# A state-space block with experts on one core: dt kept in PSUM, two sums moved from TensorE to GpSimd, new places

**Trace summary.** One profiled execution on the slowest core, in us unless ns is written; L12 is line 12 of the kernel. 1 busy time (PEld: TensorE's weight loads), 2 busy tenths in 40 slices (PEclk: granted clock), 3 DMA queues, 4 the chain that ended last, 5 costly groups with the idle time before them and its releaser, 6 DMA issues.

```text
span 528.3 us, 6695 instructions
## 1 busy us (share of the span) xinstructions
PE 462.1 (87%) x1786; PEld 267.0 (51%) x1786; DVE 432.6 (82%) x819; ACT 363.8 (69%) x625; POOL 359.0 (68%) x406
## 2 busy tenths in 40 slices
PE   3609648778999899989999899979998899999997
PEld 3206534455445554665556554654565546644543
DVE  2387898998989989997899799979999998754442
ACT  4495585679668965897579957896679655346542
POOL 2528978975899669965998489966996897410000
PEclk9958986988999999997999899999999999999999
DMA  6192686554245524644455534563454442000000
GB/s 199 48 335 87 207 253 262 197 187 160 105 157 202 157 105 159 180 159 156 133 184 175 180 119 160 168 184 119 146 198 136 162 167 87 20 2 0 21 0 20
DMA packets 32329, 75.26 MB, mean 142 GB/s; under 512 B 3268, under 2 KB 15508, under 8 KB 32292
## 3 DMA queue, kind: packets, MB, share of 16 engines
q1 hardware_dynamic: 31916, 74.81, 43.6%
q10 hardware_dynamic: 376, 0.03, 0.1%
HBM read 72.16 MB, written 2.62 MB: 142 GB/s over the span
## 4 chain that ended last, share of the span: by engine, by line
PE 47%; ACT 13%; issue 5%; POOL 5%; DVE 4%; DVEq 0%; POOLq 0%; ACTq 0%
PE y_bank L942 14%; ACT decay L681 8%; PE x_bank L856 4%; PE r_bank L930 4%; PE p_bank L910 3%; PE p_bank L918 3%; PE p_bank L914 3%; PE p_bank L911 3%; PE p_bank L920 3%; PE p_bank L919 3%; PE misc L869 3%; POOL hc L561 2%; ACT work L689 1%; DVE work L1177 1%; POOL acc L565 1%
## 5 line engine op out<-in xcount | busy, mean ns | idle before, releaser
L942 PE MATMUL y_bank<-work,w_sb 128*128 128x512 f32 (+1 forms) x208 | 113.5, 634 | 0.0
L561 POOL TENSOR_TENSOR hc<-h_s,c_all 128x512 f32<-128x512 f32 x77 | 99.2, 1288 | 13.3 <-DVE h_s L1168 13.3
L565 POOL TENSOR_TENSOR acc<-acc,hc 128x512 f32<-128x512 f32 x77 | 100.1, 1300 | 6.0
L1177 DVE SCALAR_TENSOR_TENSOR work<-p_bank,vec,work 128x512 f32<-128x512 f32 (+1 forms) x104 | 76.7, 737 | 28.0 <-ACT work L689 26.7
L689 ACT ACTIVATE work<-p_bank,vec 128x512 f32<-128x512 f32 (+1 forms) x104 | 70.5, 678 | 36.6 <-PE p_bank L914 36.6
L1157 DVE TENSOR_TENSOR in_bank<-u_bank,b_all 128x512 f32<-128x512 f32 x128 | 88.4, 691 | 2.0
L705 ACT ACTIVATE work<-work 128x512 f32<-128x512 f32 (+1 forms) x104 | 62.8, 625 | 36.3 <-DVE work L1186 20.6
L681 ACT ACTIVATE decay<-dt_sb,a_neg 128x512 f32<-128x512 f32 x128 | 81.1, 710 | 7.1 <-DVE dt_sb L1095 7.0
L1168 DVE TENSOR_TENSOR_SCAN h_s<-decay,carry,in_bank 128x512 f32<-128x512 f32 x64 | 81.6, 1275 | 1.1
L1168 DVE TENSOR_TENSOR_SCAN h_s<-decay,in_bank 128x512 f32<-128x512 f32 x64 | 77.7, 1214 | 4.3 <-POOL acc L556 3.3
L556 POOL TENSOR_TENSOR acc<-h_s,c_all 128x512 f32<-128x512 f32 x51 | 65.2, 1279 | 12.6 <-DVE h_s L1168 10.5
(11 more groups left out here) (155 smaller groups left out, 698.2 us busy)
## 6 DMA issues: line engine op xcount, KB each, us to landing
b_all<-bc_scratch SPq DMA_DIRECT2D x64, 512.0 KB, 4.7
c_all<-bc_scratch SPq DMA_DIRECT2D x64, 512.0 KB, 4.1
x_sb<-in_L_attn_x_dram SPq DMA_DIRECT2D x8, 256.0 KB, 4.5
out_dram<-v SPq DMA_DIRECT2D x8, 256.0 KB, 2.4
work<-in_L_ffn_w_dram SPq DMA_DIRECT2D x2, 704.0 KB, 5.2
w_sb<-in_L_ffn_w_dram SPq DMA_DIRECT2D x1, 704.0 KB, 8.3
bc_scratch<-bc_rows SPq DMA_DIRECT2D x8, 64.0 KB, 4.2
decay<-in_L_wmod_dram SPq DMA_DIRECT2D x1, 384.0 KB, 3.5
```

Of the source, the lines that this page charges most:

```text
L561: pool.tensor_tensor(hc[:, t % 2, :], h, c_all[:, slot(k, n), :], ALU.mult).then_inc(cmul, 1)
L565: pool.tensor_tensor(a, a, hc[:, t % 2, :], ALU.add).then_inc(acc_step, 1)
L942: pe.matmul(y_bank[:, :], w2_sb[0:m, j, :], hg[0:m, slot_of(k, q), :], start=first, stop=last)\
L1177: dve.scalar_tensor_tensor(z_sb[0:m, g % ZRING, :], p1_bank[0:m, :], vec[0:m, B1 + j:B1 + j + 1], u3[0:m, g % 2, :], ALU.add, ALU.mult).th ...
```

**Timings so far.**

| | before |
|---|---|
| median of three (lowest, highest) | 527.5 us (527.45, 530.47) |
| profiled execution: time, span | 530.1 us, 528.3 us |
| TensorE busy, granted clock | 462.1 us (87%), 0.948 |
| VectorE busy | 432.6 us (82%) |
| ScalarE busy | 363.8 us (69%) |
| GpSimd busy | 359.0 us (68%) |
| GpSimd acc add L565, 128x512 f32 | x77, mean 1300 ns |
| chain that ended last | PE 47%; ACT 13%; issue 5%; POOL 5%; DVE 4% |

**Task.**

```
mod = (silu(c) @ wmod): sa, ca, ga, sb, cb, gb per batch     # ga, gb kept away from 0
h  = layernorm(x) * (1 + ca) + sa                             # x: 4 x 1024 x 128, float32
xc = silu(conv1d(h, 4 taps, per feature) + conv_b)
dt = softplus(xc @ xdt_w.T @ dt_w.T + dt_b);  B = xc @ b_w.T;  C = xc @ c_w.T
h_t[d,n] = exp(dt*A[d,n]) * h_{t-1}[d,n] + dt*B[n]*xc[d]      # 16 states, over time
y  = sum_n h_t[d,n]*C[n] + D*xc                               # D*xc: the skip term
x  = x + ga * y                                               # "x2"
h  = layernorm(x) * (1 + cb) + sb
r  = softmax(h @ gate.T); the two best of 8 by r + gate_b keep their weight r
e_i(h) = silu((h@w1+b1) * (h@w3+b3)) @ w2 + b2                # hidden 176, 8 experts and a shared one
x  = x + gb * (sum_i r_i e_i(h) + shared(h))                  # out
```

**Change tried.**

- 1+exp and dt are written into misc in place of one_e (which goes) and of dt_sb; ScalarE copies dt to dt_sb ahead of the decays, and u is taken from misc.
- For all chunks but the first, ScalarE scales xc by D in place once u is made, and GpSimd adds it to the sum that begins at state 12. The first chunk keeps the transposed add.
- The output is transposed in y_bank with no x2; ScalarE copies it to v2, and GpSimd adds x2 there. For the last two chunks VectorE adds x2 from y_bank directly.
- All places are laid anew (most of those lines are left out here), POOL_LAG goes from 5 to 6, the Silu table load from place 2 to 10 and MOMENTS from 4 to 3.

```diff
+SKIP_GROUP = 3
-SCAN = dict(decay_end=1, gates=5, x2_start=19)
-SUMS = (24, 24, 31, 31, 35)
+SCAN = dict(decay_end=7, skip=13, gates=13, x2_start=23)
+SUMS = (23, 25, 27, 31, 33)
-HEAD = dict(x2_stats=4, x2_out=6, xn2=8, xn2_t=9, ... route_t=31, route_out=32, weight=34, bias=32, out_1=57,
-            out_sum=60, out_2=62)
+HEAD = dict(x2_stats=3, x2_out=5, xn2=7, xn2_t=10, ... route_t=31, route_out=32, weight=34, bias=32, out_1=57,
+            out_sum=58, out_2=60, out_add=62)
...
@@ GpSimd: product(k, n)
                     pool.tensor_tensor(a, h, c_all[:, slot(k, n), :], ALU.mult).then_inc(cmul, 1)
+                    if k and i == SKIP_GROUP:
+                        pool.wait_ge(cmul, NS * k + n + 1)
+                        pool.wait_ge(skip_ready, k)
+                        pool.tensor_tensor(a, a, xc[:, k % 2, :], ALU.add).then_inc(acc_step, 1)
...
+            def output_add(k):
+                pool.wait_ge(out_moved, k + 1)
+                pool.wait_ge(x2_done, k + 1)
+                pool.tensor_tensor(v2[:, :], v2[:, :], x2[:, k % 2, :], ALU.add).then_inc(out_ready, 1)
...
+                if (k := due("out_add", t)) is not None and k < FAST:
+                    output_add(k)
@@ ScalarE: softplus_exp, softplus_log, decays
-                act.activation(one_e[:, :], z_abs[:, :], ACT.Identity, bias=1.0).then_inc(eone_ready, 1)
+                act.activation(misc[:, :], z_abs[:, :], ACT.Identity, bias=1.0).then_inc(eone_ready, 1)
...
-                act.activation(l_one[:, :], one_e[:, :], ACT.Ln).then_inc(lone_ready, 1)
+                act.wait_ge(miss_ready, k + 1)
+                act.activation(l_one[:, :], misc[:, :], ACT.Ln).then_inc(lone_ready, 1)
...
                 if first == 0:
                     act.wait_ge(dt_ready, k + 1)
+                    act.activation(dt_sb[:, :], misc[:, :], ACT.Copy).then_inc(dt_saved, 1)
+                    act.wait_ge(dt_saved, k + 1)
...
+            def skip_term(k):
+                act.wait_ge(u_ready, k + 1)
+                act.activation(xc[:, k % 2, :], xc[:, k % 2, :], ACT.Identity, scale=vec[:, DPAR:DPAR + 1])\
+                   .then_inc(skip_ready, 1)
...
             def output(k):
                 act.wait_ge(out_ps, k + 1)
-                act.activation(v2[:, :], misc[:, :], ACT.Copy).then_inc(out_ready, 1)
+                act.activation(v2[:, :], y_bank[:, :], ACT.Copy).then_inc(out_moved, 1)
@@ TensorE: experts_out, residual_start, output, xn1_t
                 if first and k:
-                    pe.wait_ge(v2_ready, k)
+                    pe.wait_ge(*((out_moved, k) if k <= FAST else (out_ready, k)))
...
-                pe.wait_ge(xc_ready, k + 1)
...
-                add_transposed(x2_bank, xc[:, k % 2, :], gate_diag[:, 1, :], False)
+                if k == 0:
+                    pe.wait_ge(xc_ready, 1)
+                    add_transposed(x2_bank, xc[:, 0, :], gate_diag[:, 1, :], False)
...
-                if k + 3 < NCH:
-                    pe.wait_ge(dt_ready, k + 4)
-                elif k:
-                    pe.wait_ge(out_ready, k)
-                pe.wait_ge(x2_done, k + 1)
-                pe.matmul(misc[:, :], ident[:, :], x2[:, k % 2, :], start=True, stop=False)
                 pe.wait_ge(v2_ready, k + 1)
-                add_transposed(misc, v2, ident[:, :], True).then_inc(out_ps, 1)
+                tok_to_feat(y_bank, v2[:, :].rearrange("p (s d) -> p s d", s=SUB)).then_inc(out_ps, 1)
...
-                    pe.wait_ge(dt_ready, k)
-                    if k >= 4:
-                        pe.wait_ge(out_ready, k - 3)
+                    pe.wait_ge(dt_saved, k)
+                    pe.wait_ge(u_ready, k)
@@ VectorE: step_size, step_sum, scan_input, output
-                dve.scalar_tensor_tensor(misc[:, :], one_e[:, :], 1.0, l_one[:, :], ALU.is_gt, ALU.mult)\
+                dve.scalar_tensor_tensor(misc[:, :], misc[:, :], 1.0, l_one[:, :], ALU.is_gt, ALU.mult)\
...
-                dve.tensor_tensor(dt_sb[:, :], misc[:, :], z_pos[:, :], ALU.add).then_inc(dt_ready, 1)
+                dve.tensor_tensor(misc[:, :], misc[:, :], z_pos[:, :], ALU.add).then_inc(dt_ready, 1)
...
-                dve.wait_ge(dt_ready, k + 1)
+                dve.wait_ge(dt_saved, k + 1)
...
-                dve.tensor_tensor(u_bank[:, :], dt_sb[:, :], xc[:, k % 2, :], ALU.mult).then_inc(u_ready, 1)
+                dve.tensor_tensor(u_bank[:, :], misc[:, :], xc[:, k % 2, :], ALU.mult).then_inc(u_ready, 1)
...
+            def output(k):
+                dve.wait_ge(out_ps, k + 1)
+                dve.wait_ge(x2_done, k + 1)
+                dve.tensor_tensor(v2[:, :], y_bank[:, :], x2[:, k % 2, :], ALU.add).then_inc(out_ready, 1)
```

More of the change, by code:

```diff
@@ L57 @@
 FAST = NCH - 2
[L60 to L68, removed]
@@ L69 @@
-G_LAST = (18, 19, 23, 25, 26, 27, 28, 29, 30, 33, 35, 37, 37)
+Z_AT = (15, 17, 19, 21, 24, 27, 29, 31, 32, 34, 38, 42, 44)
+S_AT = (19, 19, 21, 34, 38, 38, 38, 42, 43, 46, 49, 51, 53)
+G_AT = (29, 30, 35, 37, 39, 40, 43, 45, 47, 49, 52, 53, 55)
+Z_LATE = (15, 16, 17, 19, 22, 25, 27, 30, 32, 32, 35, 38, 41)
+S_LATE = (16, 18, 24, 33, 26, 33, 31, 35, 33, 35, 35, 40, 40)
+G_LATE = (29, 29, 31, 32, 34, 35, 36, 37, 38, 40, 41, 42, 42)
+Z_LAST = (14, 17, 19, 21, 23, 24, 26, 27, 28, 28, 31, 33, 35)
+S_LAST = (17, 19, 22, 23, 22, 26, 25, 27, 31, 31, 36, 32, 38)
@@ L72 @@
+G_LAST = (17, 22, 24, 25, 26, 27, 29, 31, 32, 34, 36, 37, 39)
 AHEAD = dict(x_stats=3)
-PREP = dict(xn1=1, xn1_t=3, h_t=3, conv_1=6, conv_2=6, conv_silu=8, bc=10, rows=11, sizes=12, ends=18, softplus=21,
-            miss=23, log=24, base=24, l_zero=25, dt=26, decay_1=27, decay_2=28, decay_3=30, decay_4=30, decay_5=31)
+PREP = dict(xn1=1, xn1_t=3, h_t=4, conv_1=6, conv_2=6, conv_silu=9, bc=11, rows=11, sizes=13, ends=14, softplus=21,
+            miss=23, log=25, base=22, l_zero=25, dt=26, decay_1=27, decay_2=28, decay_3=30, decay_4=30, decay_5=31)
@@ L76 @@
 DECAYS = dict(decay_1=(0, 3), decay_2=(3, 6), decay_3=(6, 9), decay_4=(9, 12), decay_5=(12, 14))
-SCAN = dict(decay_end=1, gates=5, x2_start=19)
-SUMS = (24, 24, 31, 31, 35)
+SCAN = dict(decay_end=7, skip=13, gates=13, x2_start=23)
+SUMS = (23, 25, 27, 31, 33)
 FIRST_START = 2
 FIRST_SUMS = tuple(2 * n + 3 for n in range(NS))
-HEAD = dict(x2_stats=4, x2_out=6, xn2=8, xn2_t=9, h2=10, mask=11, low=9, high=12, logits=11, n_max=12, route_exp=24,
-            route_1=24, route_2=25, route_3=28, route_5=31, route_t=31, route_out=32, weight=34, bias=32, out_1=57,
-            out_sum=60, out_2=62)
@@ L86 @@
[L86 to L91, removed]
+HEAD = dict(x2_stats=3, x2_out=5, xn2=7, xn2_t=10, h2=10, mask=11, low=9, high=12, logits=12, n_max=12, route_exp=25,
+            route_1=24, route_2=25, route_3=30, route_5=31, route_t=31, route_out=32, weight=34, bias=32, out_1=57,
+            out_sum=58, out_2=60, out_add=62)
@@ L92 @@
+LATE = dict(route_exp=25, route_1=25, route_2=27, route_3=27, route_5=29, route_t=29, route_out=30, weight=30,
+            bias=31, out_1=44, out_sum=46, out_2=50, out_add=50)
+LAST_HEAD = dict(route_exp=14, route_1=15, route_2=15, route_3=16, route_5=20, route_t=20, route_out=21, weight=23,
+                 bias=23, out_1=39, out_sum=43, out_2=44, out_add=42)
+MOMENTS = 3
 TAIL = 4
-SILU_TABLE = 2
+SILU_TABLE = 10
 TIMES = {}
@@ L127 @@
 VRING = 1
-POOL_LAG = 5
+POOL_LAG = 6
 def pooled(k, q):
@@ L225, in adds_before @@
 def adds_before(k, i):
-    return sum(len(g) - 1 for a in range(k) for g in groups(a)) + sum(len(g) - 1 for g in groups(k)[:i])
+    return (sum(len(g) - 1 for a in range(k) for g in groups(a)) + sum(len(g) - 1 for g in groups(k)[:i])
+            + max(k - 1, 0) + (k > 0 and i > SKIP_GROUP))
 def adaln_kernel(nc, x, conv_w, conv_b, xdt_w, dt_w, dt_b, b_w, c_w, a_log, d_par, gate_w, gate_b,
@@ L322, in adaln_kernel @@
         x2 = sb("x2", [P, 2, CH])
-        one_e = sb("one_e", [P, CH])
         v2 = sb("v2", [P, CH])
@@ L362, in adaln_kernel @@
         dram_in zdt_ready zdt_abs zdt_used eneg_ready eone_ready lone_ready miss_ready lzero_ready base_ready
-        dt_ready u_ready decay_ready ub_done scan_done carry_done cmul acc_step acc_used
+        dt_ready u_ready skip_ready dt_saved decay_ready ub_done scan_done carry_done cmul acc_step acc_used
         x_used x2_ready x2_done h2_ready hh_ready hi_ready lo_ready lg_ready nmax_ready ls_ready
@@ L366, in adaln_kernel @@
         rwh_ready rwr_ready rwm_ready r3_ready rwT_ready rwt_ready
-        p3_ready u3_done p1_ready z_done s_done rwb_ready hg_done hg_pool r_saved w2_done v2_ready out_ps out_ready"""
+        p3_ready u3_done p1_ready z_done s_done rwb_ready hg_done hg_pool r_saved w2_done v2_ready out_ps out_moved out_ready"""
         S = {n: sem(n) for n in names.split()}
@@ L376, in adaln_kernel @@
          dram_in, zdt_ready, zdt_abs, zdt_used, eneg_ready, eone_ready, lone_ready, miss_ready, lzero_ready, base_ready,
-         dt_ready, u_ready, decay_ready, ub_done, scan_done, carry_done, cmul, acc_step, acc_used,
```

(35 more changed lines are left out.)

**Estimate beforehand.** The prediction took TensorE to bound a step except its last 9 us, which were ScalarE's. From 18.9 us saved it took 4.2 for the dt copy and 3.5 for waits, about 11 us: 516.5 us, range 507 to 527.

**Effect.** New time over old: 0.9413, so faster.

| | before | after |
|---|---|---|
| median of four (lowest, highest), one sitting | 529.0 us (527.45, 532.75) | 498.3 us (497.16, 500.04) |
| ratio, 95% interval | | 0.9413 (0.935 to 0.9477) |
| span of the profiled execution | 528.3 us | 495.9 us |
| start to the first x2 statistics | 78.8 us | 74.5 us |
| to the second | 53.2 us | 46.9 us |

The steps are cut where VectorE starts the statistics of x2, once a chunk. Most of the gain, 17.9 us, is in the five steady steps: 56.0 us each before, 52.5 us after.

A forecast was written before the change was run, and what follows sets the result against it.

The forecast's parts named there:

- 18.9 us of TensorE's work that goes away: TensorE, per chunk: x2 identity product, float32 output transposes and skip term's add, 2.48 us; 18.9 us at most in all.
- new copy of dt on ScalarE: ScalarE, ahead of the decays: copies dt from PSUM to SBUF, some 0.6 us, some 7 on the path; 4.2 us back.
- new waits between engines: Whole step: VectorE at 51.3 of 57 us leaves 54 to 55 us a step, so 3.5 us of saving is lost.
- the places only as a risk: All engines' queues: the new places might fit worse, which with late GpSimd adds and the dt copy gives about 535 us.
- the last 9 us of a step as ScalarE's: End of a step: ScalarE is busy all 9.0 us and its decays are in the chain of waits.
- TensorE sets the pace inside a step: Chunk from 237 to 294 us: TensorE is the busiest engine, 55.2 of 57 us, against VectorE's 51.3.
- the 11 us of the sum: Whole kernel: net saving of about 11 us, from 18.9 - 4.2 - 3.5.
- the other 6 us of the sum's 18.9: TensorE, output's transposes: four float32 products, 1.17 us a chunk, give way to four transposes, 0.44 us.
- GpSimd's two adds: GpSimd's queue: 2.6 us a chunk, 48.8 of 57 us busy; if late, about 535 us; slower by over 1%: 0.10.

**Why the prediction fell short.**

The prediction said 516.5 us (507 to 527), faster by some 11 us: 18.9 us of TensorE's work that goes away, less 4.2 for a new copy of dt on ScalarE and 3.5 for new waits between engines. Measured were 498.3 us, 30.7 us faster. The direction was right, the size and its reason were not.

**The main cause is the order of the work that the new places set, not the work taken off TensorE.** With the code of before and only the places new, the kernel took 507.8 us in place of 528.4: 20.6 of the 30.7 us. More than half of that, 11.6 us, came in the old code from one number, the place of one tile of hidden units (tile 9 of 13, from 35 to 34 in the steady chunks), which removes no work. With that place alone put back in the changed kernel, 8.9 us were lost again. Of the 17.9 us that the five steady steps gained, that place alone gives 10.7, the other places then 2.3, and the new code on top of them 4.8.

Before, TensorE stood 1.5 to 2.0 us at each step boundary until ScalarE, with decays ahead in its queue, had copied the routing weights, and tile 9's matmuls came only behind that wait. ScalarE's addition to the tile stood in turn behind a normalisation, a table load and a Silu, and VectorE waited up to 2.7 us for it. One place earlier, the tile's six matmuls fill TensorE's wait and the addition comes ahead of the normalisation. Which of the two gave how much was not tried apart.

What the lower clock cost depends on the order around it. In the kernel before, at five of the six boundaries, the granted clock fell to 0.50, the lower of two levels (1.2 GHz), and matmuls took 0.63 in place of 0.39 us. But at the one boundary where it stayed at 1.00, VectorE waited the same 2.7 us and the moved tile gained the same 2.8 us. With the place put back in the changed kernel, a wait of about 1.5 us cost 0.5 to 0.7 us a step while the clock held, and 2.3 to 2.6 us where it fell.

**The step that failed: the new places were counted as nothing.** The prediction summed durations of instructions that vanish and named the places only as a risk; they measured 20.6 us. It also had the sign in hand: it read the last 9 us of a step as ScalarE's, with TensorE busy 7.80 of them, and did not ask what TensorE's 1.2 idle us there led to. The first 6 us of the same step, 237 to 243, have VectorE busy 3.25 us and a clock of 0.54. The term of 3.5 us that it took off, because VectorE would hold a step at 54 to 55 us, failed with it: the steady steps came to 52.5 us, with VectorE idle 1.0 us in one.

**"TensorE sets the pace inside a step" was half right.** It rested on TensorE being busy 55.2 of 57 us. Putting 13 us of the removed work back on TensorE as idle products (15.7 us by their busy rows) cost 3.2 us, since VectorE needs 51.6 us of a 52.5 us step anyway. TensorE's busy share before also held matmuls at half clock, 0.63 us long. The Trainium skill ("Trainium Kernel Development and Optimization", section "Performance Expectations") calls matmul busy time a bad metric of how close a kernel is to roofline, because matmuls are pipelined; the trace agrees: a step that showed TensorE busy 51.0 of 52.5 us took in some 2 us of extra rows and then showed 52.2 of 53.0.

**That the removed work came out near its forecast is luck.** On top of the new places the new code is worth about 10 us (0.9607 to 0.9413 of before), close to the 11 us of the sum. But in the old places the same code was slower, 543.5 against 528.4 us, by a wait that the sum did not have: the output's transposes now sit in y_bank, and the next chunk's first product into it waits 2.7 us for ScalarE's copy behind six decays. Moving that copy one place earlier, and tile 9 with it, took 20.8 us off. Of the 10 us in the new places, 3.2 are the 13 us of TensorE's work that were put back. For the rest the traces offer the other 6 us of the sum's 18.9, in the output's transposes, which were not put back, and two of VectorE's softplus operations, which now read a PSUM operand and take 5.6 us less in all than with the old code in the same places. No run took these apart.

**The copy of dt** was right in place and size: 0.60 us, in the chain ahead of the decays. What it costs by itself was not measured.

**GpSimd's two adds** were named as the strongest way to a slower kernel. They take 1.3 us each, GpSimd reaches 46.0 us of a 52.5 us step, and no wait for them shows among the large ones; the slower kernel, with the new code in the old places, came by y_bank, not by GpSimd.

**What to carry to other kernels.**

Where several engines work through fixed queues, look first for the short wait of the busiest engine at each step boundary and see what else could be issued there: here one tile moved by one place was worth 11.6 us, and 13 us of TensorE's work 3.2. A place can order several engines at once, so follow the tile through each of their queues: VectorE's wait before was set by what stood ahead of one addition on ScalarE. Look at the clock as well, but check it against a step in which it held before blaming it. A change that moves an output to another bank moves a wait with it, so price the copy that frees that bank by its place in its own engine's queue.

**What the runs showed of the hardware.**

In the kernel before, the granted clock fell to 0.50 within or right behind TensorE pauses of 1.5 to 2.0 us, for some 3.5 us each time and 6.8 us once. It also fell at pauses of 1.5 us with one place put back in the changed kernel, and of 2.7 us with the new code in the old places. The pause alone does not tell: one of 1.94 us before, one of 1.48 us in the run with the place put back and one of 2.84 us in the changed kernel (ending at 108.7 us) left the clock at 1.00. The Trainium skill ("TensorE: Matmul & The Clock Gate", section "Part 1: The HAM clock gate (the "warmup" mystery)") says that the clock has two levels and that activity releases the throttle; the trace agrees on the levels, with matmuls of 0.63 us at 0.50 and 0.39 us at 1.00.

Some VectorE operations with both operands in SBUF were long while GpSimd worked, and steady with one in PSUM. Groups on VectorE, before and after (busy us, mean ns):

```profile
L1080 DVE SCALAR_TENSOR_TENSOR xn<-one_e,z_abs 128x512 f32<-128x512 f32 x8 | 9.8, 1227 | 8.2 <-ACT one_e L668 8.2
L1101 DVE TENSOR_TENSOR u_bank<-dt_sb,xc 128x512 f32<-128x512 f32 x8 | 8.8, 1097 | 0.0
```
```profile
L1118 DVE TENSOR_TENSOR u_bank<-misc,xc 128x512 f32<-128x512 f32 x8 | 5.5, 688 | 0.7 <-ACT dt_sb L692 0.7
L1100 DVE SCALAR_TENSOR_TENSOR xn<-misc,z_abs 128x512 f32<-128x512 f32 x8 | 5.4, 679 | 8.8 <-ACT misc L681 8.8
```

Before, the product u took 0.67 to 1.44 us from SBUF: 1.03 to 1.44 us in the six cases where a GpSimd multiplication was under way at its start, ending each time about 0.55 us after that, and 0.67 and 0.70 us in the other two. From PSUM it took 0.67 to 0.70 us. With the old code in the new places u took 0.67 to 0.70 us from SBUF as well, with no such GpSimd operation under way at its start. The Trainium skill ("SBUF — State Buffer", section "SBUF: two separate sides") says that a VectorE operation with two SBUF inputs and a GpSimd operation that reads SBUF take a shared port in turn, each for its whole length; these durations agree.
